# First queries and keys projected straight into their column tiles, one scheduled order of all work, four query buffers

### Which function is being tuned?

```python
Q = split_heads(x @ qw, HEADS)
K = split_heads(x @ kw, HEADS)
V = split_heads(x @ vw, HEADS)
score = jnp.einsum('bhqd,bhkd->bhqk', Q, K) / jnp.sqrt(jnp.float32(d))
causal = jnp.tril(jnp.ones((1, 1, s, s), dtype=score.dtype))
score = score - NEG * (1.0 - causal)
weights = jax.nn.softmax(score, axis=-1)
attn = jnp.einsum('bhqk,bhkd->bhqd', weights, V)
return merge_heads(attn) @ ow
...
x = _layernorm(x + _L0_attn_ref(x, qw, kw, vw, ow), axis=-1)
x = _layernorm(x + _L0_ffn_ref(x, weight, bias), axis=-1)     # xd @ wd.T + bias, both quantised
```

### What was edited?

1. The first 512 queries and the first 1024 keys of the first eight heads are no longer projected for 128 features and stacked by transfers. For each of the four pairs of heads (`d`) TensorE projects the pair's 32 features three times, into three column tiles of one bank ("lift"), ScalarE copies the high part to all bands and VectorE overwrites the low band; the queries are scaled by 0 or 1 for each half. There are 12 lifts, which take the place of one query and two key projections.
2. `plan` is now one list for all engines, made by a model of engine, bank and transfer times that takes at each point what can start first. Scores no longer wait for the whole front: late projections can stand between the steps.
3. Four query buffers in place of three; projections go through single banks, three in rotation, in place of pairs; the shift rows are issued by SyncE in place of ScalarE and come from the projections' banks; the FFN weight is loaded and quantised late, in the last chunk.
4. `MASKED` is empty, so all masks of the diagonal pieces stay on VectorE.

```diff
-QBUFS = 3
+QBUFS = 4
...
 def turn_of(oc, i):
-    return i * IC + oc
+    return oc * QC + i
...
+    jobs = [*lift("k", 1, 0, 1), *v(0), *lift("q", 0, 2), *lift("k", 0, 2), *lift("q", 0, 3), *lift("k", 0, 3),
+            *lift("k", 1, 2, 3), *v(1), *keys(0, 1), *asked(0, 1), *v(2), *v(3), *asked(1, 0), *keys(1, 0),
+            *asked(1, 1), *keys(1, 1)]
...
+    first = [*lift("q", 0, 0, 1), *lift("k", 0, 0, 1)]
+    jobs[:0] = first
+    for k in range(len(first)):
+        fill(job_ready(0) + BACK)
+        do_job(0)
+    while s_next < NSTEP or pv_next < NSTEP:
...
+        _, _, kind, k, start = min(options)
+        fill(start)
...
-RINGS = [("proj", "v"), ("weights", "piece", "shift", "sums", "half_out", "turn_heads", "turn_deq")]
+RINGS = [("lift", "proj", "v", "shift"), ("weights", "piece", "sums", "half_out", "turn_heads", "turn_deq")]
+RING_SLOTS = (BANKS, SLOTS)
...
+            def lift(t, b, d):
+
+                item = ("lift", t, b, d)
+                once(q_in[0] if t == "q" else k_in[b], LANDED if b else 2 * LANDED)
+                pe.wait_ge(*free_for(item))
+                x = xqT if t == "q" else xT
+                for ic in range(IC):
+                    for term in range(TERMS):
+                        row = term * TERM_ROWS
+                        last = nc.tensor.matmul(slot(item)[row:row + TERM_ROWS, 0], w[t][:, ic, d:P:OCP],
+                                                x[:, ic, b * CH:(b + 1) * CH], start=ic == 0, stop=ic == IC - 1,
+                                                tile_position=(0, row))
+                last.then_inc(made(item)[0], 1)
...
+            def lift(t, b, d):                      # ScalarE
+                item = ("lift", t, b, d)
+                act.wait_ge(*made(item))
+                if t == "k":
+                    nc.scalar.activation(k_first[:ONES_ROW, d, b * CH:(b + 1) * CH], slot(item)[:ONES_ROW, 0],
+                                         ACT.Copy).then_inc(lift_high, 1)
+                else:
...
+                    for half in range(2):
+                        nc.scalar.activation(q_st[:ONES_ROW, d // PAIRS, d % PAIRS, half], slot(item)[:ONES_ROW, 0],
+                                             ACT.Copy, scale=halves[:ONES_ROW, half:half + 1]).then_inc(lift_high, 1)
...
+            def lift(t, b, d):                      # VectorE
+                item = ("lift", t, b, d)
+                dve.wait_ge(lift_high, LIFT_HIGHS[item])
...
+                if t == "k":
+                    rows = k_first[low, d, b * CH:(b + 1) * CH]
+                    last = nc.vector.tensor_tensor(rows, raw, rows.bitcast(F32), ALU.subtract)
...
             def shift(n):
                 act.wait_ge(*made(("shift", n)))
                 if n >= 2:
-                    act.wait_ge(rows_in, (n - 1) * PARTS * 16)
+                    act.wait_ge(rows_in[n - 2], PARTS * LANDED)
...
-                act.wait_ge(*freed(("shift", n)))
-                for part in range(PARTS):
...
-                    act.dma_start(q_st[TOP_ROW + part:TOP_ROW + part + 1, n % QBUFS].rearrange(
```

More of the change, by code:

```diff
@@ L13 @@
+import itertools
 from contextlib import ExitStack
@@ L25 @@
 AX_X = mybir.AxisListType.X
+AX_XY = mybir.AxisListType.XY
 NCORES = 8
@@ L161 @@
     20: [("norm2", 1), ("attn_out", 2), ("norm1", 2)], 22: [("grid", (2,))]}
[L162 to L165, removed]
-MORE_BANK = 6
[L167 to L210, removed]
@@ L212, in plan, with rest @@
+WAKE_FIRST, WAKE_LINEAR = 3, 3
+DEPTH = 6
+EARLIER, LATER = {"waiting": 851, "urgent": 300, "piece": 218, "score": 0, "pv": -100}, 145
+WAKE_TIME, WAKE_MARGIN, LATER_FRONT, SPACING = 215, 100, 0, 433
+MASKED = ()
+BEHIND, LEAD = 600, 4000
+MORE_BANK = 6
+def rest():
+    beside = [[] for _ in range(NSTEP)]
     groups = lambda qc, i: [n for n, (g, c) in enumerate(CHUNKS) if c == qc and g // (NG // IC) == i]
@@ L229, in plan @@
     after += [("norm2", u) for u in late]
[L232 to L290, removed]
@@ L291, in plan, with pe, on, act_on @@
-    assert at == len(queue)
-    return first, beside, after
-BEFORE, BESIDE, AFTER = plan()
+    return beside, after
+def plan():
+    beside, after = rest()
+    lift = lambda t, b, *pairs: [("lift", t, b, d) for d in pairs]
+    keys = lambda oc, i: [("proj", "k", oc, i, b) for b in range(2)]
+    asked = lambda oc, i: [("proj", "q", oc, i, 0)]
+    v = lambda i: [("v", i, b) for b in range(2)]
+    jobs = [*lift("k", 1, 0, 1), *v(0), *lift("q", 0, 2), *lift("k", 0, 2), *lift("q", 0, 3), *lift("k", 0, 3),
+            *lift("k", 1, 2, 3), *v(1), *keys(0, 1), *asked(0, 1), *v(2), *v(3), *asked(1, 0), *keys(1, 0),
+            *asked(1, 1), *keys(1, 1)]
+    queue = [(n, item) for n in range(len(CHUNKS)) for item in pieces(n)]
+    clock = {"pe": 1500.0, "act": 2500.0, "dve": 9000.0, "pool": 9000.0}
+    flat, done = [], {}
+    banks = {b: [0.0, b] for b in range(BANKS)}
+    slots = [0.0] * SLOTS
+    turns = itertools.count(BANKS + 1)
+    landed = {"k": 0.0, "q": 0.0}
+    queue_free = QUEUE_FREE
+    started, copied, exps_at, waiting = {}, {}, {}, []
+    heads_done = s_next = pv_next = p_next = 0
+    front, credit, mode = True, 0.0, "all"
+    def pe(ready, cost, columns="all"):
+        nonlocal mode
+        start = max(clock["pe"], ready + BACK if ready else 0)
+        clock["pe"] = start + cost + (SWITCH if columns != mode else 0)
+        mode = columns
+        return clock["pe"] + SIGNAL
+    def on(engine, ready, cost):
+        clock[engine] = max(clock[engine], ready) + cost
+        return clock[engine]
+    def act_on(ready, columns):
+        return on("act", ready, ACT_COLUMN * columns + ACT_FIXED)
+    def dma(ready, time):
+        nonlocal queue_free
+        queue_free = max(queue_free, ready + LANDING - 700) + time
+        return queue_free + 700
+    def next_bank():
+        return min(banks, key=lambda b: banks[b][1])
+    def bank_ready():
+        return banks[next_bank()][0]
+    def take_bank(free=None):
+        b = next_bank()
+        banks[b] = [free, next(turns)]
+        return b
+    def needs(n, item):
+        _, _, p, j, kc, _ = item
+        g, qc = CHUNKS[n]
+        oc, d = divmod(g * PAIRS + p, OCP)
+        first = ("lift", "q", 0, d) if oc + qc == 0 else ("queries", n)
+        return first, ("lift", "k", kc, d) if oc == 0 and kc < 2 else ("stack", oc, kc)
+    def piece_cost(item):
+        diagonal = item[4] == item[3] // 2 and item[1] not in MASKED
+        return 2 * (DVE_COLUMN * item[-1] + DIAGONAL_FIXED) if diagonal else DVE_COLUMN * 2 * item[-1] + DVE_FIXED
+    def gives(item):
+        if item[0] == "lift":
+            return [item]
+        if item[1] == "k":
+            return [("stack", item[2], 2 * item[3] + item[4])]
+        return [("queries", n) for n, (g, qc) in enumerate(CHUNKS)
+                if n >= PAIRS and g // (NG // IC) == item[2] and qc == item[3]]
+    def due(item):
+        if item[0] == "v":
+            step = next(s for s in range(NSTEP) if STEPS[s][1] // 2 == 2 * item[1] + item[2])
+            return clock["pe"] if pv_next + LAG + 1 >= step and not front else 1e9
+        at, out = clock["dve"], gives(item)
+        for n, work in queue[p_next:]:
+            if any(need in out for need in needs(n, work)):
+                break
+            at += piece_cost(work)
+        else:
+            return 1e9
+        return at - (LIFT_LEAD if item[0] == "lift" else K_LEAD if item[1] == "k" else Q_LEAD)
+    def dues():
+        out, later = [], 1e9
+        for item in reversed(jobs):
+            later = min(due(item), later - SPACING)
+            out.append(later)
+        return out[::-1]
+    def job_ready(k):
+        item = jobs[k]
+        kinds = {(j[0], j[1]) if j[0] == "proj" else j[0] for j in jobs[:k]}
+        if ((item[0], item[1]) if item[0] == "proj" else item[0]) in kinds and item[0] != "lift":
+            return None
+        if item[0] == "v":
+            ready = max(LOADED["v"], LOADED["k"][item[1]])
+        elif item[0] == "lift":
+            ready = LOADED["q"][0] if item[1] == "q" else LOADED["k"][item[2]]
+        else:
+            t, oc, i, b = item[1:]
+            ready = max(LOADED[t][i if t == "q" else 2 * i + b], landed[t] - PAIR_OF_PASSES)
+        return max(ready, bank_ready())
+    def do_job(k):
+        ready = job_ready(k)
+        item = jobs.pop(k)
+        at = pe(ready, 2 * PAIR_OF_PASSES, "heads" if item[0] == "lift" else "all")
+        flat.append(item)
+        if item[0] == "lift":
+            for _ in range(2 if item[1] == "q" else 1):
+                at = act_on(at, CH)
+            for _ in range(2 if item[1] == "q" else 1):
+                at = on("dve", at, 1.08 * CH + 137)
+            done[item] = at
+        elif item[0] == "v":
+            at = act_on(at, CH)
+            done[item] = at
+        else:
+            t, oc, i, b = item[1:]
+            high = act_on(max(at, landed[t]), CH)
+            at = act_on(high, CH)
```

(217 more changed lines are left out.)

323 lines of the change are left out of this document (157 added, 166 removed).

### What did one profiled run look like?

How to read it: one execution, slowest core, us unless ns; L and a number is a source line. 1 busy time by engine, 2 the same in 40 slices (tenths; PEclk the granted TensorE clock), 3 DMA queues, 4 the chain that set the end, 5 groups by cost and what they waited for, 6 DMA issues and landing times.

```text
span 351.3 us, 5461 instructions; the slowest of 8 cores (345.3 to 351.3 us)
## 1 busy us (share of the span) xinstructions
PE 318.4 (91%) x1898; PEld 183.9 (52%) x1898; DVE 245.8 (70%) x512; ACT 186.5 (53%) x370; POOL 91.0 (26%) x122
## 2 busy tenths in 40 slices
PE   5895399967988999999999999999999999999884
PEld 1271258543544655556566555656655565565452
DVE  6013358749899887788888788877767618945864
ACT  1030413254445486764858776575877656655513
POOL 9700322132221400024330003332000323512532
PEclk9999579989999999999999999999999999999999
DMA  6999796996010080000000000100000000000001
GB/s 144 233 207 167 171 127 148 125 174 77 5 45 2 3 195 2 1 2 24 26 25 24 1 2 0 47 3 2 2 0 2 0 5 1 2 32 30 3 0 60
DMA packets 12347, 18.57 MB, mean 53 GB/s; under 512 B 1696, under 2 KB 5664, under 8 KB 12320
## 3 DMA queue, kind: packets, MB, share of 16 engines
q1 hardware_dynamic: 11808, 18.09, 26.2%
q10 hardware_dynamic: 512, 0.13, 0.2%
HBM read 8.39 MB, written 2.62 MB: 31 GB/s over the span
## 4 chain that ended last, share of the span: by engine, by line
PE 68%; DVE 14%; SPq 7%; DMA 5%; issue 2%; ACT 2%; POOL 1%; ACTq 0%; POOLq 0%; DVEq 0%
PE psum L720 20%; PE psum L691 18%; PE psum L742 18%; SPq L529 7%; DVE tops L1015 6%; DMA k_st<-parts_k 4%; PE psum L649 3%; PE psum L660 2%; DVE psum L1010 1%; PE psum L825 1%; PE psum L784 1%; PE psum L758 1%; PE psum L795 1%; PE psum L801 1%; DVE shifted L980 1%
## 5 line engine op out<-in xcount | busy, mean ns | idle before, releaser
L894 ACT ACTIVATE probs<-psum 128x512 f32<-128x512 f32 (+4 forms) x302 | 155.2, 557 | 86.7 <-PE psum L720 80.4
L1015 DVE TENSOR_REDUCE tops<-psum 128x2 f32<-128x1024 f32 x96 | 113.6, 1222 | 22.2 <-PE psum L691 21.9
L720 PE MATMUL psum<-q_st,k_st 128*128 128x512 f32 (+7 forms) x432 | 119.5, 350 | 3.7 <-issue 3.0
L691 PE MATMUL psum<-k_st,q_st 126*128 126x512 f32 (+1 forms) x320 | 103.5, 411 | 9.2 <-DVE tops L1015 4.4
L720 PEld LDWEIGHTS psum<-q_st,k_st 128*128 128x128 f32 x432 | 73.8, 189 | 66.4 <-ACT probs L894 42.1
L1157 POOL TENSOR_TENSOR probs<-probs,cut 128x256 uint32<-128x256 uint32 x64 | 48.4, 760 | 140.0 <-ACT probs L894 136.2
L1010 DVE CUSTOM_DVE_ANT_0 psum<-psum,edge 128x256 f32<-128x256 f32 (+1 forms) x128 | 68.0, 586 | 21.4 <-PE psum L691 20.8
L742 PE MATMUL psum<-probs,v_st 128*17 128x512 f32 (+7 forms) x864 | 79.6, 440 | 1.2 <-POOL probs L1157 1.1
L691 PEld LDWEIGHTS psum<-k_st,q_st 126*128 126x128 f32 x320 | 55.3, 195 | 30.7 <-issue 9.8
L742 PEld LDWEIGHTS psum<-probs,v_st 128*17 128x17 f32 x864 | 14.4, 95 | 21.9 <-ACT probs L894 9.6
L649 PE MATMUL psum<-xT,w_k 128*128 128x512 f32 x32 | 17.0, 668 | 1.5 <-DMA xT<-in_x_t 1.5
(11 more groups left out here) (79 smaller groups left out, 179.8 us busy)
## 6 DMA issues: line engine op xcount, KB each, us to landing
k_st<-parts_k SPq DMA_DIRECT2D x24, 256.0 KB, 8.0
q_st<-q_parts SPq DMA_DIRECT2D x36, 64.0 KB, 2.4
xT<-in_x_t SPq DMA_DIRECT2D x4, 512.0 KB, 13.1
q_parts<-parts_q SPq DMA_DIRECT2D x3, 512.0 KB, 6.1
xqT<-in_xq_t SPq DMA_DIRECT2D x2, 512.0 KB, 11.2
x_res<-in_x_own SPq DMA_DIRECT2D x1, 1024.0 KB, 6.5
q_st<-parts_q SPq DMA_DIRECT2D x6, 128.0 KB, 9.2
out<-result SPq DMA_DIRECT2D x3, 256.0 KB, 2.2
```

The lines of the kernel that those rows point to most:

```text
L691: last = nc.tensor.matmul(slot(item)[:, half, :keys], q_st[:TOP_ROW, n % QBUFS, p, half, at:at + P], k[:TOP_ROW, pair, kc * CH:kc * CH + k ...
L720: last = nc.tensor.matmul(slot(use)[:, 0, at * cols:(at + 1) * cols], k[:, pair, kb * P:(kb + 1) * P], q_st[:, n % QBUFS, p, half, columns ...
L894: nc.scalar.activation(probs[:, s % PROBS, h + 1 - n:h + 1, columns(s)], slot(use)[:, 0, :n * cols].rearrange("p (h q) -> p h q", h=n), AC ...
L1015: last = nc.vector.tensor_reduce(top, slot(item), AX_X, ALU.max)
```

### What were the times without the change?

| what | value |
|---|---|
| median of 3 runs | 354.33 us (350.64 to 360.03) |
| the profiled execution's own time | 353.07 us |
| its span, slowest core (3) | 351.3 us |
| spans of the eight cores | 345.3 to 351.3 us |
| TensorE (PE) busy, share of the span | 318.4 us, 91% |
| VectorE (DVE) busy | 245.8 us, 70% |
| ScalarE (ACT) busy | 186.5 us, 53% |
| GpSimd (POOL) busy | 91.0 us, 26% |
| chain that ended last, by engine | PE 68%, DVE 14%, DMA issue 7%, DMA 5% |
| first piece, first score on TensorE | 42.40 us, 74.19 us |

### What was predicted before the run?

The prediction took VectorE's work on the pieces, about 200 us, to bound the kernel. Gains of 22, 5 and 8 us less 14 us of costs made 21 us, so 354.3 - 21 = 333 us, range 318 to 349 us.

### What happened to the run time?

Change in run time: -0.79%.

The changed kernel took 350.35 us (median of 20 runs, 347.93 to 365.58) against 354.62 us (median of 20, 350.64 to 366.13) of the kernel before, with disturbed runs left out a ratio of 0.9921, 95% interval 0.9895 to 0.9946. That is 0.8%, or 2.8 us: a real gain, but far from the 21 us that were forecast, and outside the range of 318 to 349 us.

A forecast was written before the change was run, and what follows sets the result against it.

The forecast's parts named there:

- the 21 us that were forecast: Whole kernel: the predicted saving, 22 + 5 + 8 - 14 us, from 354.3 to 333 us.
- The pieces are bound by VectorE: Pieces before each chunk's scores: VectorE's maxima and accumulator reads limit them, so starting 22 us earlier gains 22 us.
- VectorE's sum of 200 us: VectorE's work on the pieces: 113.6 + 68.0 us of maxima plus some 18 us of reading accumulators.
- The 22 us themselves: Start of the kernel: first pieces at an estimated 20 us, not 42.40 us, with first stacking transfers off the path.
- The row of 42.40 us: Kernel before: the time before which the pieces' work was said to be unable to start, waiting for stacked keys.
- 5 us from VectorE's free time between 40 and 75 us: Front: maxima took only 10.46 us there; projections no longer forced ahead of the scores may give another 5 us.
- 8 us from the order and the fourth buffer: Order of work and query buffers: a better order and the fourth query buffer together may gain 8 us more.
- Of 15.4 us more for the lifts and 11 us of small copies some 14 us show: Costs: 15.4 us more on TensorE, about 11 us on VectorE; some 14 us on the path, the rest in idle time.
- The forecast's own other side: After 75 us TensorE is the limit: early start gives 10 us, lifts cost 15.4 us whole, total 359.7 us.

### Why was the prediction wrong?

**Main cause.** TensorE's work, not VectorE's, sets the pace, and the change spends TensorE's freed time on more TensorE work: it took out 12.1 us of idle time before the first score, while projections and lifts, early and late ones together, took 12.6 us more. Until the first score, on the mean of eight cores (a product's time counted up to the start of the next; 1.5 us ahead of TensorE's first instruction and small items are left out):

| TensorE until the first score, us | before | changed |
|---|---|---|
| idle | 15.0 | 2.9 |
| products that only keep it awake | 3.7 | 7.5 |
| projections and lifts | 23.5 | 28.6 |
| values' projections | 13.1 | 13.1 |
| products of pieces | 12.1 (18 pieces) | 12.7 (23 pieces) |
| first score at | 69.5 | 66.2 |

Five more projections, 7.4 us, now stand behind the first score, where there were none. So projections and lifts grew from 23.5 to 36.1 us in all; that takes up what the direct way into the column tiles had made free, 12.1 us of idle time. The runs show it from both sides: with half of each lift left out (some 10 us of TensorE work) the kernel took 343.69 us, 6.7 us less than the change, and with each lift made twice (20.0 us more in the traces) 370.62 us, with 18.1 us more before the first exponential and nothing given back after it. What they leave open is ScalarE's share: once the scores run, taking 20.5 us of products away gave 10.1 us, and loads of weights for the scores waited 35.9 us for exponentials, which no run shortened.

**The pieces are bound by VectorE, so an earlier start of them is worth its whole length, 22 us.** This is the step that failed. In the kernel before VectorE was 70% busy and idle for 22.2 and 21.4 us before the two kinds of maxima, nearly all of it waiting for products; TensorE was 91% busy and 68% of the chain. The forecast took VectorE's sum of 200 us as the limit without asking who waited for whom. With 47.9 us of maxima left out of the changed kernel it still took 344.85 us, 4.4 us less; with 20.5 us of the pieces' products left out, 337.72 us, 11.6 us less. By the Trainium skill, "Trainium Kernel Development and Optimization", section Performance Expectations, busy time of matmuls is a bad measure of how close a kernel is to its limit. The trace agrees: the same 432 products of the scores count as 119.5 us busy in the kernel before and as 107.9 us in the changed one, so busy time holds more than work. The waits of the other engines and these two runs decided the matter. The rows of the scores, before and changed:

```profile
L720 PE MATMUL psum<-q_st,k_st 128*128 128x512 f32 (+7 forms) x432 | 119.5, 350 | 3.7 <-issue 3.0
```
```profile
L943 PE MATMUL psum<-q_st,k_st 128*128 128x512 f32 (+7 forms) x432 | 107.9, 347 | 0.0
```

**The 22 us themselves** were mis-sized. The row of 42.40 us was the first piece on the chain of waits, not the first of all; on that core the first ran at 38.59 us:

```profile
38.59 0.77 PE L691 MATMUL psum<-k_st,q_st 126*128 126x256 f32 x2 [0.82 <-DMA k_st<-parts_k]
```

It runs at 22.43 us on the slowest core of the changed kernel. The medians over the cores are 35.3 and 20.5 us, so 14.8 us. That the stacking transfers would be off the way to the first piece was right.

**5 us from VectorE's free time between 40 and 75 us, 8 us from the order and the fourth buffer.** Little of either is seen. The maxima there did grow from 10.46 to 16.33 us, but the scores didn't follow: after the first exponential the changed kernel takes 279.7 us, the one before 278.1. With three query buffers in place of four it took 351.16 us against 350.35 (3.8 us more when each is set against its own runs of the kernel before), so the fourth brought at most half of the 8. The order as such was not tested alone; the third chunk's first exponential, at 119.3 us before and 119.7 us now, says that up to there it bought nothing beyond the projections that it had moved.

**Of 15.4 us more for the lifts and 11 us of small copies some 14 us show.** This term may have been near by luck; no run sets it apart. Making the lifts twice over moved the end of the trace by 18.8 us of 20.0, and halving them gave back 6.7 of 10. The copies took the 11 us of VectorE, but their price was not tested; TensorE stood idle for only 2.9 us before the first score, so little of them can show there.

**What the forecast passed over.** The shift rows' issue moved from ScalarE to SyncE. With that put back alone the kernel took 354.33 us, 1.0055 times the one before: without this small part the change would have been a loss. Put together from the marks: the changed kernel is 2.8 us earlier at the first exponential and loses 1.6 us after it. To that belong 7.4 us of moved projections, against them 4.3 us of ScalarE's issues and the five pieces more that now stand ahead of the first score, an estimated 2.8 us (12.7 us for 23). That makes 0.3 us; the 1.3 us up to the measured 1.6 no run here separates. And before the first score TensorE's clock stood at 1.2 GHz for 13.7 us on the mean of the cores in the kernel before and for 3.8 us in the changed one, a gain that the forecast has no term for. The Trainium skill, "Trainium Kernel Development and Optimization", section Key Constraints, says that issuing transfers from several engines at once saves only the issuing sequencer's time. The trace agrees, and here it is just this time that counts: 1.15 us of ScalarE for a pair of issues.

**The forecast's own other side**, TensorE as the limit with the early start worth 10 us and the lifts whole, for 359.7 us, had the right engine, but a loss where a small gain was measured. It had no term for ScalarE's 4.3 us, and the rest of the difference, about 4 us, fits what the new front takes out: 12.1 us of idle time and some 10 us at 1.2 GHz. No run here prices these apart.

### What carries over to other kernels?

Before pricing an earlier start, find the engine for which the others wait, and add up its own work from the new start on: filling its gaps with more of its own work moves little (here 12.1 us of gaps became 12.6 us of projections and lifts). An engine with 200 us of work in a span of 350 and long waits for products isn't the limit; a test that halves its work alone, beside one that halves the other's, tells so in two runs. Transfers that are issued in the middle of a loop are worth trying from an engine with nothing to compute, even where its queue is long: here that was worth 4.7 us.

### What did the runs show of the hardware?

In the changed kernel the granted clock of TensorE at the start goes with how late a core's inputs land, and the wait is not the whole cost. The first lift starts between 7.5 and 11.0 us on the eight cores. On cores 0, 6 and 7, where it starts by 9.1 us, the clock stays at 2.4 GHz in the front, and their spans are 343.1, 344.9 and 342.3 us; on cores 1 to 4, idle for 3.8 to 4.4 us before it, the clock stands at 1.2 GHz for 6.8 us, and their spans are 347.7 to 349.0 us. On core 5, idle for 2.6 us, it is 3.4 us and 345.6 us. Core 4 waited 4.36 us and then took 6.26 us for the first two query lifts, where two key lifts take 3.66 us at full clock, 2.6 us more. The kernel before had fewer of the products that only keep TensorE awake: on its slowest core the clock fell to 1.2 GHz at 34.5 us, within an idle time of 5.69 us, and stood there for 13.7 us.

Three column tiles of 32 features work side by side: a lift's six products of 512 columns take TensorE as long as the two of a projection into 128 features. In the changed kernel two key lifts in a row, 24 entries of the trace, took 3.66 us; in the kernel before two key projections in a row, 8 entries, took 3.60 us at the same clock.

```profile
27.39 3.60 PE L649 MATMUL psum<-xT,w_k 128*128 128x512 f32 x8
```

So a lift is as dear as a projection of four times its features, and twelve of them stand where three projections stood.
